# First attention: class columns of two images copied ahead of a group of transfers, and the list of expert tiles made later on VectorE

## What was changed

GpSimd: the class columns of images 6 and 7 are no longer copied at the head of the turns for images 5 and 6. Both are copied in the turn of image 5, behind the bias sum and the routed rows and ahead of the first group of transfers. VectorE: `full_tiles` and `first_list` leave the turn of image 7. The first now follows the output of image 7, the second follows the last aggregate of the token rows. The operations themselves are the same.

```diff
             front(2, 0)
             for u in range(2, BATCH):
-                if u + 1 < BATCH:
+                if u < 5:
                     front(u + 1, (u + 1) % 2)
                 with_bias(u, u % 2)
                 if u - 2 < FIRST_IMAGES:
                     routed_rows(u - 2)
                 if u == 5:
+                    front(6, 0)
+                    front(7, 1)
                     pool.wait_ge(z["rows_ready"], 2 * FIRST_IMAGES)
                     scatter(0)
...
                     place_rows(0)
                 elif u == 6:
                     choose(1)
-                elif u == 7:
-                    full_tiles()
-                    first_list()
 
             dve.sem_inc(z["y_free"], 1)
             front(0)
...
             for u in range(BATCH):
                 body(u, u % 2, u == 0, u + 1 < BATCH)
             output(BATCH - 1, 1)
+            full_tiles()
 
             dve.wait_ge(z["sc_sb"], 1)
...
             aggregate(nc, mem, range(FIRST_ROWS, CLS - 1))
             nc.vector.bn_aggr(mem["mv"][:, CLS - 1, :], mem["bn"][:, CLS - 1, :]).then_inc(z["mv_ready"], 1)
+            first_list()
             dve.wait_ge(z["yc_ps"], 1)
```

## What the kernel has to compute

```python
h = tok(x)                                            # (8, 256, 256)
h = concatenate([broadcast(cls_tok), h], axis=1)      # (8, 257, 256)
h = h + L0_attn(layernorm(h))
h = h + L0_ffn(layernorm(h))
h = h + L1_attn(layernorm(h), ...)
h = h + L1_ffn(h, ...)

def L0_attn(x):
    q, k, v = split(x @ W_qkv + b_qkv, 3)
    attn = q @ k.T * 0.25
    attn = softmax(sps_pro(attn))        # sps_pro: times 0.1, 0.3, 1, 1.5 or 2 by the band of sigmoid(attn)
    return (attn @ v) @ W_proj + b_proj

def L0_ffn(x):
    w, idx = top_k(x @ Wr, 2)
    comb = sum(softmax(w)[:, :, None] * one_hot(idx, 8), axis=1)
    y = (silu(x @ W1[e]) * (x @ W3[e])) @ W2[e]       # for each expert e
    return sum over e of comb[e] * y[e]
```

## Where the time went without the edit

| what | value |
|---|---|
| median of 3 runs | 1172.21 us (1169.65 to 1175.4) |
| profiled execution, its time | 1172.84 us |
| its span | 1170.6 us |
| mean granted TensorE clock | 0.969 |
| PE busy | 1011.5 us (86%) |
| VectorE busy | 736.0 us (63%) |
| ScalarE busy | 394.5 us (34%) |
| GpSimd busy | 480.2 us (41%) |

### Its profile

How to read it: one execution, slowest core, us unless ns; L and a number is a source line. 1 busy time by engine, 2 the same in 40 slices (tenths; PEclk the granted TensorE clock), 3 DMA queues, 4 the chain that set the end, 5 groups by cost and what they waited for, 6 DMA issues and landing times. The chain is left out here.

```text
span 1170.6 us, 21305 instructions
## 1 busy us (share of the span) xinstructions
PE 1011.5 (86%) x6770; PEld 725.2 (62%) x6770; DVE 736.0 (63%) x1830; ACT 394.5 (34%) x962; POOL 480.2 (41%) x596
## 2 busy tenths in 40 slices
PE   0066899689999998888999999998789999899997
PEld 0065777546777774455666666665369998566665
DVE  7984667464422223687777777757506776587883
ACT  0151444223222224244345444343224443223221
POOL 4981242434100003534324224021036776488885
PEclk9977999899999999999999999998899999999999
DMA  9910900115211111663563563463040000000000
GB/s 315 343 53 24 337 1 1 36 46 162 77 60 59 59 59 37 127 127 79 119 126 91 102 130 98 72 129 103 22 173 0 0 0 1 1 9 9 18 18 18
DMA packets 66819, 94.94 MB, mean 81 GB/s; under 512 B 9273, under 2 KB 58889, under 8 KB 65329
## 3 DMA queue, kind: packets, MB, share of 16 engines
q1 hardware_dynamic: 63536, 85.48, 27.5%
q0 software_dynamic: 3200, 8.43, 2.3%
HBM read 53.28 MB, written 40.34 MB: 80 GB/s over the span
## 5 line engine op out<-in xcount | busy, mean ns | idle before, releaser
L1695 PE MATMUL ex_ps<-we_raw,ex_xT 128*128 x320 | 116.5, 487 | 0.9 <-ACT ex_xT L1434 0.9
L2260 ACT ACTIVATE fa_eT<-fa_ps 128x512 f32<-128x512 f32 x128 | 72.7, 591 | 67.6 <-PE fa_ps L2782 66.1
L2466 DVE TENSOR_REDUCE fa_nm<-fa_ps 128x2 f32<-128x514 f32 x128 | 82.7, 690 | 11.2 <-PE fa_ps L2718 11.1
L3592 PE MATMUL qf_ps<-qf_wg,qf_xT 128*128 128x352 f32 x272 | 87.5, 466 | 1.4 <-ACT qf_xT L3380 1.4
L459 PE MATMUL tk_ps<-tk_u,tk_qb 64*32 64x64 f32 x1024 | 27.1, 292 | 68.1 <-POOLq L326 56.8
L1596 DVE COPY ex_hT<-ex_ps 128x384 f32<-128x384 f32 x40 | 22.3, 558 | 89.7 <-PE ex_ps L1706 89.7
L2782 PE MATMUL fa_ps<-fa_qs,fa_ks 128*128 128x256 f32 x256 | 60.9, 332 | 12.0 <-ACT fa_eT L2260 10.3
L1695 PEld LDWEIGHTS ex_ps<-we_raw,ex_xT 128*128 128x128 f32 x320 | 54.7, 190 | 22.7 <-issue 1.1
L459 PEld LDWEIGHTS tk_ps<-tk_u,tk_qb 64*32 64x32 f32 x1024 | 25.3, 159 | 69.8 <-issue 69.8
L2718 PE MATMUL fa_ps<-fa_ks,fa_qs 126*128 126x258 f32 x256 | 61.0, 332 | 7.4 <-DVE fa_nm L2466 2.7
L3592 PEld LDWEIGHTS qf_ps<-qf_wg,qf_xT 128*128 128x128 f32 x272 | 49.1, 190 | 28.8 <-issue 4.6
(11 more groups left out here) (547 smaller groups left out, 2397.9 us busy)
## 6 DMA issues: line engine op xcount, KB each, us to landing
x_rows<-tk_zero SPq DMA_DIRECT2D x8, 2176.0 KB, 17.3
we_raw<-in_L_ffn_W SPq DMA_DIRECT2D x24, 384.0 KB, 8.1
fa_qs<-fa_qk_rows SPq DMA_DIRECT2D x14, 514.0 KB, 8.4
fa_ks<-fa_qk_rows SPq DMA_DIRECT2D x28, 257.0 KB, 10.4
ex_xin<-x_rows SPq DMA_DIRECT2D x40, 128.0 KB, 2.0
y_rows<-ex_y SPq DMA_DIRECT2D x40, 128.0 KB, 1.7
fa_rsb<-fa_rs_rows SPq DMA_DIRECT2D x32, 132.0 KB, 2.8
fa_qk_rows<-fa_qhl SPq DMA_DIRECT2D x32, 128.5 KB
```

Source lines behind the costliest of these rows:

```text
L1695: last = mm(ps[:, bank + t % 2, 0:HD], xT[:, t % 2, k, :], raw[:, ds(e, 1), m, k * HD:(k + 1) * HD], start=(k == 0), stop=(k == KC - 1))
L2260: cp(eT[:, j % 8, :], ps[:, ST + j % 2, :], ACT.Exp).then_inc(z["e_ready"], 1)
L2466: nc.vector.tensor_reduce(nm[:, :, j], ps[:, b:b + 2, 0:TOK], AX.X, ALU.max, negate=True).then_inc(z["max_done"], 1)
L3592: last = mm(ps[:, GB + 2 * g + a, 0:HALF], xT[:, k, :], wg[:, g, k, a * HALF:(a + 1) * HALF], start=(k == 0), stop=(k == KC - 1))
```

## Expected

TensorE was taken to bound the kernel; 8.13 (pause) + 2.71 (slow products) + 1.11 (list wait) = 11.95 us, less about 0.6 for small waits, gave 1172.2 - 11.4 = 1160.8 us, range 1156.5 to 1165.5.

## On the chip

The kernel now needs 0.76% less time.

The changed kernel takes 1164.25 us (median of 6 runs, 1162.02 to 1167.58) against 1172.2 us: a ratio of 0.9924, with a 95% interval of 0.9904 to 0.9945. Timed again on another occasion, beside 11 runs of the kernel before (1174.11 us), it took 1164.84 us, a ratio of 0.9925 (0.9905 to 0.9946). Its profiled execution took 1164.96 us with a span of 1163.2 us and a mean granted clock of 0.971.

What follows compares the result with a forecast made beforehand.

Steps and rivals of the forecast that it cites:

- The wait is GpSimd's program order: Before image 7's queries: TensorE idles 8.13 us for the class column GpSimd copies behind eight indirect transfers; the change removes this.
- The slow products are the clock: Twelve products behind the pause: 5.48 us against 2.77 an image earlier, at about half clock; without the pause, 2.71 us gained.
- No new wait for the column of image 6: Image 6's class column comes at about 192.4, its products start at 193.24: 0.8 us to spare, no new wait.
- The bias sums are ready in time: GpSimd's two bias sums of 1.29 us, behind transfers that start as before, are ready in time.
- new small waits: Allowance of about 0.6 us against the gain, chiefly for the class queries' mask.
- the class queries' mask: Mask that GpSimd still makes behind the transfers; named as chief source of the small waits, about 0.6 us in all.
- The list: VectorE's list ahead of image 7's output costs TensorE 1.11 us; moved, that wait goes and its parts fit into idle time.
- What follows keeps its length: Work after the removed waits starts earlier and keeps its length, apart from about 0.6 us for small waits.
- the way to the other side: After 560 us the granted clock (0.97 to 0.98) falls another 0.02 over 610 us, returning 12 us: 1172.5; chance of slower 0.03.

## Afterwards

### Why the prediction was right in its direction, and what it missed

The prediction said 1160.8 us, within 1156.5 to 1165.5, and faster. Measured were 1164.25 us: inside the range, faster by 0.76% (interval 0.55% to 0.96%), and 3.5 us above the forecast. The main cause of the gain is that TensorE no longer stands idle for 8.1 us before the queries of image 7, and that its clock no longer falls in that pause. With the two columns copied ahead of the transfers and nothing else changed, the stage came out 9.7 us shorter (140.87 us for 150.56) and the kernel took 0.9895 (0.9863 to 0.9927) and 0.9928 (0.9908 to 0.9949) of its time. With the list moved and nothing else, the stage came out 0.55 us shorter; beside the moved columns the list was worth 0.94 us of the stage (139.93 us for 140.87).

- **The wait is GpSimd's program order: right.** TensorE waited 8.13 us for one class column that GpSimd copied only behind eight indirect transfers. With the column behind four of them the wait was 2.55 us, and it ended 0.1 us after the copy; with the column ahead of all, there was none. The profile named no releaser ("issue"), and the place had to be found by comparing the end of GpSimd's copy (215.83) with the start of the products (215.93).
- **The slow products are the clock: right in mechanism and size.** Before, the twelve products took 5.48 us at a granted clock of 0.51, which is the lower of the two levels, 1.2 GHz; after, 2.77 us at 1.00, the level of 2.4 GHz. With the pause filled by matmuls whose result is thrown away, everything else left alone, they took 2.84 us at 1.00 and the stage was 2.77 us shorter. The transfers ran beside them all the same. The Trainium skill says of this, under "TensorE: Matmul & The Clock Gate", section "What's actually happening", that "the default state is throttled, and activity releases the throttle"; by that rule idling has a price behind it, and these traces agree with their 0.51 against 1.00.
- **No new wait for the column of image 6: right,** by the margin forecast. Its copy ended at 190.2 us and its products began at 191.05, the forecast 0.8 us later; the copy for image 7 ended behind it, at 190.56.
- **The bias sums are ready in time: right, but they cost something else, and that was missed.** The prediction set 0.6 us aside for new small waits and named the class queries' mask; that one never waited. The wait that came is 0.94 us of TensorE, for VectorE's choice of experts. Before, GpSimd's two bias sums lay 9 us apart, since the second had to wait for image 5. Now both come behind the transfers as one block, 213.47 to 216.00, just when VectorE copies eight small columns. That copy took 0.35 us before, just behind one sum, and takes 1.74 after (214.30 to 216.04): it ends 0.04 us after the sums do. With the columns alone it takes 1.72 us too. With the column of image 7 behind four transfers the two sums lie apart, the copy takes 0.35 us, and the wait is gone. In the stage this took back 1.14 us: the lead over the kernel before shrank from 11.02 to 9.88 us there. The Trainium skill, "SBUF — State Buffer", section "SBUF: two separate sides", calls the port pair that VectorE and GpSimd share "an exclusive lock, not a bandwidth split"; a copy that ends with the sums agrees, though no run here took that lock alone. By that section the pair is held for one whole instruction; here the copy, begun at 214.30 us within the first sum, also sat out the second, which began at 214.71.
- **The list: right about the wait, too high about its worth, which was put at 1.11 us.** Making the list ahead of image 7's output cost TensorE 1.11 us there, and that wait went. Both halves of the list fit where they were put: 0.75 us stayed idle behind the second. But of the gain 0.30 us were lost by the next wait, for the class probabilities, which rose from 0.71 to 1.01 us with both parts and with the list alone. VectorE now starts on the class scores 0.84 us after ScalarE starts to copy them, where it was 0.40. GpSimd's transfers run on both sides of that place; whether they hold VectorE up was not tested.
- **"What follows keeps its length": the step that failed in the traces.** First the stage: the prediction's sum for it was 11.95 us, less 0.6 us for small waits, and the trace showed 10.63: 11.02 for the pause and the clock, 1.14 taken back at the choice of experts, 1.04 for the wait on the list, 0.30 taken back behind it. Behind the stage the changed kernel then took 915.86 and 913.41 us in two traces, against 910.46 in the one trace of before. Three steps in the second attention make up 4.1 us of it in both: there the granted clock falls to half for some microseconds, at the same distance from the start of the experts, and the clock of those stretches is 0.83, 0.81 and 0.86 against 1.00, 0.91 and 1.00. The rest lies in the last microseconds of the kernel, 1.3 us more than before in the one trace and 1.4 us less in the other. A price of this kind, a lower clock behind 560 us, stood in the prediction as the way to the other side, at 12 us; it came earlier, from 485 us on, and a third as large. (By the prediction's own figures, 1160.8 and 12, that way ends at 1172.8 us and not at the 1172.5 that it gives.)

What stays open: why these stretches have the low clock in the changed kernel. The same three steps were in the trace with the column behind four transfers (0.83, 0.81 and 0.86), which also has the list moved; the columns alone had one of them in one trace and none in the other; the list alone had none of the three in its one trace. So in these traces neither half brings them all by itself, and in both traces of the changed kernel they lie at the same places. TensorE's waits ahead of them don't settle it: they were 1.45 and 3.54 us in the changed kernel ahead of the first two, 1.11 and 3.19 us in the kernel before, and nothing above 0.5 us ahead of the third in either. But the times don't confirm a cost: side by side the change and the columns alone had ratios of 0.9925 and 0.9928, each uncertain by 0.2%. And the stage's 10.6 us, a ratio of 0.991, lie within both intervals of the change. Whether the whole gain falls short of the stage's gain is not settled by the times.

### What to carry to other kernels

Where one engine does small hand-offs for another (here a copy of 0.2 us) and also issues long runs of transfers, the hand-offs belong ahead of the run if their inputs are there by then: eight indirect transfers kept 11 us of GpSimd's program order to themselves. A wait that shows as "issue" is looked for in the program's semaphores, and its price includes the slow products behind it (here a third as much again). Work that used to be spread out and now comes as one block should be checked against what the neighbouring engine does at that moment.

### What the runs showed of the hardware that was not expected

- In one trace a short pause already cost clock. After 8.13 us without a product the next twelve took 5.48 us (2.71 more than at full clock); after 2.55 us they took 4.53 us (1.76 more), at a granted clock of 0.61 over them, though it had shown 1.00 through the pause itself (over the 8.13 us it had shown 0.70).
- A VectorE copy of 128x8 values took 0.35 us where it began just behind a bias sum of GpSimd, and 1.74, 1.72 and 1.73 us where it began within the first of two in a row; each time it ended 0.03 to 0.04 us behind the second sum.
- Spells at half clock in the second attention came alike in two executions of one kernel (0.83, 0.81 and 0.86 in three stretches) and in one of a kernel that differed by the place of one column, where a kernel that differed only by the place of a list had 1.00, 0.91 and 1.00 in one execution and 1.00, 0.81 and 1.00 in another.
- With the pause filled by useless matmuls the whole kernel took 0.9955 (0.9939 to 0.9970) of its time, where the stage alone accounts for 0.9976.
